# Other places for the first layer's side steps in a two-layer attention and expert kernel

**Trace summary.** The page is one execution under the profiler, slowest core; times in us unless marked ns, Lnnn a source line. Parts: engine busy times, 40 slices in busy tenths (PEclk is TensorE's granted clock), DMA queues, the critical chain, the costliest instruction groups (busy, mean ns, idle before and its releaser), DMA issues.

```text
span 1261.9 us, 22914 instructions
## 1 busy us (share of the span) xinstructions
PE 1040.7 (82%) x7482; PEld 552.9 (44%) x7482; DVE 782.5 (62%) x2431; ACT 649.6 (51%) x1253; POOL 574.4 (46%) x651
## 2 busy tenths in 40 slices
PE   3988589999889999869776876757999789889777
PEld 2622169533334343313232344425889445434433
DVE  5597453578787878786554754654444478667541
ACT  1205342576667666556454553434344467557466
POOL 5274400247373737378386684560000444535463
PEclk8658699999999999898787987777999899889789
DMA  5942257743232424123132140343888353344211
GB/s 141 239 129 59 72 169 205 213 110 86 50 84 52 93 44 93 35 58 80 25 89 75 41 100 23 82 115 106 241 243 248 86 121 87 92 95 116 47 52 43
DMA packets 122552, 130.53 MB, mean 103 GB/s; under 512 B 13968, under 2 KB 105424, under 8 KB 122224
## 3 DMA queue, kind: packets, MB, share of 16 engines
q1 hardware_dynamic: 115872, 116.09, 35.7%
q0 software_dynamic: 6144, 12.60, 4.0%
q10 hardware_dynamic: 432, 0.52, 0.2%
HBM read 83.13 MB, written 52.48 MB: 107 GB/s over the span
## 4 chain that ended last, share of the span: by engine, by line
PE 61%; DVE 17%; issue 8%; another core or an unknown queue 5%; ACT 4%; DMA 2%; POOL 2%; SPq 1%; POOLq 0%; DVEq 0%; ACTq 0%
PE ps_banks L582 8%; PE ps_banks L623 8%; DVE a_neg_max L876 8%; PE ps_banks L628 5%; PE ps_banks L589 5%; PE ps_banks L1784 5%; PE ps_banks L668 3%; PE ps_banks L726 3%; PE ps_banks L1797 2%; PE ps_banks L1539 2%; PE ps_banks L1525 2%; PE ps_banks L720 2%; PE ps_banks L634 2%; DVE a_masked L882 2%
## 5 line engine op out<-in xcount | busy, mean ns | idle before, releaser
L876 DVE TENSOR_REDUCE a_neg_max<-ps_banks 128x1 f32<-128x512 f32 x512 | 324.0, 682 | 101.8 <-PE ps_banks L589 75.8
L771 ACT ACTIVATE a_probs<-ps_banks 128x512 f32<-128x512 f32 x512 | 279.2, 599 | 161.5 <-PE ps_banks L582 131.9
L582 PE MATMUL ps_banks<-q_strip,k_strip 53*128 53x512 bf16 (+3 forms) x1024 | 285.4, 360 | 91.2 <-DVE a_neg_max L876 39.9
L589 PE MATMUL ps_banks<-k_strip,q_strip 51*128 51x512 bf16 (+3 forms) x1024 | 306.4, 371 | 18.4 <-DVE a_neg_max L876 13.5
L882 DVE CUSTOM_DVE_ANT_0 a_masked<-ps_banks,mask_wide 128x384 bf16<-128x384 f32 (+3 forms) x512 | 223.6, 486 | 145.7 <-PE ps_banks L589 80.4
L773 ACT ACTIVATE a_probs<-ps_banks 128x512 f32<-128x512 f32 x256 | 144.9, 599 | 136.3 <-PE ps_banks L540 86.4
L1059 POOL DMA_INDIRECT tokens<-made,at x96 | 93.2, 971 | 163.3 <-DMA made<-work 134.5
L582 PEld LDWEIGHTS ps_banks<-q_strip,k_strip 53*128 53x128 bf16 x1024 | 72.8, 96 | 182.6 <-issue 82.2
L623 PE MATMUL ps_banks<-a_probs,v_aug 128*32 128x512 f32 x1024 | 146.0, 644 | 0.5 <-ACT a_o_strip L778 0.2
L589 PEld LDWEIGHTS ps_banks<-k_strip,q_strip 51*128 51x128 bf16 x1024 | 75.1, 96 | 141.9 <-issue 56.5
L1021 POOL CAST a_q_parts<-a_q_whole 128x512 bf16<-128x512 f32 x16 | 9.8, 611 | 182.7 <-ACT a_q_whole L812 182.7
(11 more groups left out here) (258 smaller groups left out, 1715.7 us busy)
## 6 DMA issues: line engine op xcount, KB each, us to landing
work<-in_pack SPq DMA_DIRECT2D x40, 450.0 KB
q_rows<-a_q_parts SPq DMA_DIRECT2D x96, 128.0 KB
k_rows<-a_k_parts SPq DMA_DIRECT2D x96, 128.0 KB
q_strip<-q_rows SPq DMA_DIRECT2D x64, 192.0 KB
k_strip<-k_rows SPq DMA_DIRECT2D x64, 192.0 KB
work<-in_w SPq DMA_DIRECT2D x32, 256.0 KB, 3.1
sent<-in_zeros SPq DMA_DIRECT2D x14, 512.0 KB, 8.4
work<-sent SPq DMA_DIRECT2D x56, 128.0 KB, 3.3
```

The source lines that it names most:

```text
L582: mm = pe.matmul(sbank[:, at:at + hi - lo], k_now[rows(js, ROW_END), slot, kt * P:(kt + 1) * P], q_now[rows(js, ROW_END), slot, lo:hi], st ...
L589: mm = pe.matmul(mbank[:, at:at + hi - lo], q_next[rows(jm, ROW_SHIFT), slot, qt * P:(qt + 1) * P], k_next[rows(jm, ROW_SHIFT), slot, lo:h ...
L771: act.activation(probs[si // 4 % 2][:, si % 4, :], bank, ACT.Exp).then_inc(sems["probs"], 1)
L876: dve.tensor_reduce(neg_max[:, half, qt, hd:hd + 1], bank, AX.X, ALU.max, negate=True).then_inc(sems["max_out"], 1)
```

**Starting point.**

- median of 3: 1263.94 us
- profiled execution: 1263.75 us
- its span: 1261.9 us, 22914 instructions
- TensorE matmuls: busy 1040.7 us, 82% of the span, 7482 of them
- VectorE: 782.5 us, 62%
- ScalarE: 649.6 us, 51%
- GpSimd: 574.4 us, 46%
- chain of waits, by engine: TensorE 61%, VectorE 17%, issue 8%, ScalarE 4%

**Computes.**

```python
def reference(...):                      # x: [8, 512, 128] float32
    xn = _layernorm(x, axis=-1)
    s = _L0_attn_ref(xn, ...)            # two 64-wide attentions of 8 heads each, the second over a smoothed
                                         # sequence (holt), each with projection, residual and layer norm; then
                                         # layernorm(y + relu(y @ w_ff1.T + b_ff1) @ w_ff2.T + b_ff2)
    g = _silu(_L0_ffn_ref(xn, ...))      # 16 experts, one for each token, with a capacity
    x = x + s * g
    xn = _layernorm(x, axis=-1)
    s = _L1_attn_ref(xn, ...)            # causal, 16 heads of 8, with a bias by distance, and projection
    g = _silu(_L1_ffn_ref(xn, ...))      # 8 experts, the best 2 for each token
    return x + s * g
```

**Modification.** The first layer's steps get other places. Those with much work on VectorE or TensorE (normalisations, turned output, projection, residual, statistics, second feed-forward product, `ff1` in part) stand at even places, light ones at odd places. `LAST0` (pass 8) becomes the same table; `NEXT1` (pass 9) keeps only its four own steps. The routing steps in passes 5 and 7 move to fit. No instruction is added or removed within a step.

```diff
 MISC = {
-    0: {0: [("zTa", 2)], 1: [("ln3a", -2), ("zT", 2)], 2: [("shift", 0, 1)], 3: [("ln3b", -2), ("norm", -1, QT - 1)], 4: [("q", 2)],
-        5: [("onT", -1)], 6: [("k", 2)], 7: [("proj", -1)], 8: [("pmom", -1, 0), ("v", 1), ("load", 3)], 9: [("pmom", -1, 1), ("x2T", -2)],
-        10: [("ln1", -1), ("z", 1)], 11: [("logits", -2)], 12: [("gather", -1), ("norm", 0, 0)], 16: [("yT", -1), ("fetch", 2, 0)],
-        17: [("ff1", -1, 0)], 18: [("ff1", -1, 1)], 19: [("norm", 0, 1)], 20: [("ff1", -1, 2)], 21: [("ff1", -1, 3)],
-        22: [("shift", 1, 0)], 23: [("gate", -1), ("ff2a", -1)], 24: [("ff2", -1)], 25: [("tanh", -1), ("fmom", -1, 0)], 26: [("fmom", -1, 1)],
-        27: [("ln2", -1), ("norm", 0, 2), ("gz", -1)], 29: [("mix", -1)], 31: [("store", -1)]},
+    0: {0: [("zTa", 2)], 1: [("zT", 2)], 2: [("ln3a", -2), ("norm", -1, QT - 1)], 3: [("ln3b", -2), ("shift", 0, 1)], 4: [("onT", -1)],
+        5: [("q", 2)], 6: [("proj", -1)], 7: [("k", 2), ("pmom", -1, 0)], 8: [("v", 1), ("load", 3), ("pmom", -1, 1)], 9: [("ln1", -1)], 10: [("z", 1)],
+        11: [("x2T", -2), ("gather", -1)], 12: [("norm", 0, 0)], 13: [("logits", -2)], 15: [("yT", -1)], 16: [("fetch", 2, 0), ("ff1", -1, 0)],
+        17: [("ff1", -1, 1)], 18: [("ff1", -1, 2)], 19: [("shift", 1, 0)], 20: [("ff1", -1, 3)], 22: [("norm", 0, 1)], 23: [("gate", -1)], 24: [("ff2a", -1)],
+        25: [("tanh", -1)], 26: [("ff2", -1)], 27: [("fmom", -1, 0)], 28: [("norm", 0, 2), ("fmom", -1, 1), ("gz", -1)], 29: [("ln2", -1)],
+        30: [("mix", -1)], 31: [("store", -1)]},
     1: {0: [("zT", 2)], 2: [("shift", 0, 1)], 4: [("norm", -1, QT - 1)], 6: [("q", 2)], 8: [("k", 2)], 9: [("onT", -1)],
         11: [("v", 1)], 13: [("norm", 0, 0)], 15: [("proj", -1)], 18: [("fetch", 2, 0)], 19: [("shift", 1, 0)], 21: [("norm", 0, 1)],
         29: [("norm", 0, 2)]},
 }
 
-LAST0 = {
-    **MISC[0], 12: [("gather", -1)], 16: [("fetch", 2, 0)], 17: [("yT", -1)], 18: [("ff1", -1, 0)], 19: [("ff1", -1, 1)], 20: [("ff1", -1, 2)], 21: [("ff1", -1, 3)],
-    27: [("ln2", -1), ("gz", -1)], 29: [], 30: [("mix", -1)],
-}
-
-
-NEXT1 = {
-    **MISC[0], 1: [], 2: [("ln3a", -2)], 3: [("ln3b", -2)], 9: [], 11: [], 6: [("x2T", -2)], 7: [("logits", -2)],
-}
+LAST0 = MISC[0]
+
+
+NEXT1 = {2: [("ln3a", -2)], 3: [("ln3b", -2)], 6: [("x2T", -2)], 7: [("logits", -2)]}
...
-    NB - 3: routed(0, (13, 15, 18, 21), 25, 29, 30, 28, 31),
+    NB - 3: routed(0, (14, 16, 18, 20), 22, 28, 29, 30, 31),
     NB - 2: sends(0, *4 * (0,), *4 * (13,), *4 * (30,)),
-    NB - 1: merged(routed(1, (12, 13, 15, 16), 18, 21, 22, 23, 25), sends(12, *4 * (17,), *4 * (30,))),
+    NB - 1: merged(routed(1, (14, 15, 16, 17), 18, 21, 22, 23, 25), sends(12, *4 * (17,), *4 * (30,))),
```

**Effect.** Run time went up by 0.96%.

The kernel after takes 1276.71 us (median of 18), the one before 1263.3 us (median of 18 beside it). The ratio is 1.0096, with a 95% interval of 1.0074 to 1.0119: slower by about 13 us. The prediction was 1255 us, with 1236 to 1274 as its range. The ratio is the one on record and not the quotient of the two medians, which differs from it by up to 0.001, here and in the experiments.

What follows compares the result with a forecast made beforehand. TensorE was taken as the limit in the first layer's full passes. Of 36 us of waits at stake a quarter, 9 us, was expected back: 1264 - 9 = 1255 us, 8 in 10 between 1236 and 1274 us.

Steps and rivals of the forecast that it cites:

- the clock after 550 us: TensorE's clock of 0.83 to 0.90 after 550 us was said not to be touched by the change.
- Step 1: First layer's full passes, 250 to 500 us: of TensorE's 11.7 + 1.0 us idle on row maxima, a quarter returns.
- Step 2: Adding VectorE waits of 15.1 + 8.4 us from 510 to 850 us makes 36 us; 9 us return, giving 1255.
- Step 3: Mixed passes: shared places and moments only 12 units ahead could double 12.4 + 5.9 us of bank waits, giving 1282 us.
- Step 4: Before the q product, 12.4 us of waits for the turned output stay, though another product may show them.

**Why the prediction was wrong.**

**The main cause.** The kernel became slower (1276.71 us for 1263.3, ratio 1.0096) because the new places were also used in the passes at the border of the two layers. A pass is one batch's turn in the stream, 0 to 7 for the first layer and 8 to 15 for the second; the border is passes 5 to 8, where the routing, its transfers and the second layer's steps come in. With new places up to pass 5 alone, and in pass 5 the tail left as it was (tail: second feed-forward product, its moments, layer norm and mix, at places 23 to 30 of 32; front: all ahead of it), the kernel measured 1.0002 (0.9979 to 1.0024) of the one before, so elsewhere the new places cost nothing that these runs can show. The new tail of passes 6 to 8 alone measured 1.0042, their new front alone (with the routing steps of pass 7, which moved with it) 1.0047, and the new tail of pass 5 made the difference between 1.0041 and 1.0002. The three parts add to about 1.3%, and the whole costs 0.96%. A reason that the waits bear out is that a new tail ahead of a front of before puts the moments 5 places ahead of the statistics that wait for them, against 6 in the whole change, so the two tail figures are likely more than the tail's share there (the waits were 3.0, 2.9 and 4.8 us in passes 6 to 8, against 1.9, 0.7 and 4.1). And with the front new, putting back the tail of pass 5 beside those of passes 6 to 8 brought nothing (1.0048 against 1.0047). The intervals are 0.2 to 0.4% to either side, so the shares are rough.

**How the tail costs.** The moments of the feed-forward output moved from place 26 to 28, the layer norm from 27 to 29; the next pass's statistics stayed near the start (from place 1 to 2, in pass 9 at 2 as before). Between them GpSimd works for 10.4 us in the kernel after and 10.7 in the one before. VectorE's waits for it grew from 3.6 to 11.2 us over the kernel. Over the traces of all nine kernels these waits follow the distance between the moments and the statistics, in each pass by itself ("none" is none over 0.5 us):

| places between | wait (us) in pass 6 | pass 7 | pass 8 | pass 9 |
|---|---|---|---|---|
| 5 | 3.0, 3.0 | 1.5, 2.9 | 4.8, 4.8 | |
| 6 | 1.8, 1.9 | 0.7 | 4.1 | 4.5, 4.5, 4.5 |
| 7 | none | none | 2.1, 2.1, 2.1 | |
| 8 | none | none | 1.5, 1.5, 1.5 | 1.5, six times |

In pass 8 TensorE stood for 4.96 us, as the normalisation that frees its bank stood behind the statistics in VectorE's queue. The Trainium skill, "PSUM — Partial Sum Buffer", Engine vs sequencer instructions, says that the queues of ScalarE, VectorE and GpSimd are strict FIFO. By that statement one late operand holds up all that is queued behind it, and this trace agrees: the reciprocal began at 728.29, right after the statistics, with TensorE's transposes issued at 723.38. In pass 5 the routing's slot steps on GpSimd came ahead of the mix as well, which then ended 7.1 us into pass 6; the 5 to 6 us that pass 5 had gained were given back there and in the passes behind.

**The clock takes a second toll.** In passes 6 to 9 TensorE idled 9.3 us more and was busy 5.4 us more for the same work. The granted clock has two levels, full (2.4 GHz) and half (1.2 GHz), so the time at half is twice the length times the missing share: in pass 8, 2 x 0.16 x 74.1 = 23.7 us before, 2 x 0.21 x 79.9 = 33.6 us after, and over passes 6 to 9 about 105 and 126 us. It isn't a matter of one trace: over 20 executions the kernel after had a mean granted clock of 0.879, the one before 0.886 over 31. With the front alone new, 7.2 of the 9.6 us that passes 6 and 7 lost were such busy time. The Trainium skill, "TensorE: Matmul & The Clock Gate", HAM oscillation, puts the penalty at half of the throttled time. By that page the 21 us would be worth 10 us, an estimate; the rows show 5.4, so the measurement decides. The prediction had said that the clock after 550 us isn't touched; that missed too.

**Step 1 of the prediction: of the time that TensorE waits for row maxima in the full passes, 12.7 us, a quarter goes.** Nearly so, and cancelled. In passes 1 to 4 those waits fell from 12.4 + 1.0 to 10.1 + 1.0 us, but 4.5 us of waits for the copied sums came in for them, because the normalisation moved one place nearer to that copy. Idle time there was 22.2 us before and 22.9 after. A step moved away from one neighbour is moved toward another.

**Step 2: with the waits of the passes behind, 9 us back out of 36, and so 1255 us.** This is the step that failed, and it failed between the waits and the time. The waits of the score and max matmuls for row maxima did fall by about a quarter, from 31.8 to 23.3 us in passes 1 to 8, 8.5 us in these two traces. In sum none of it came back as time. In passes 5 to 8 these waits fell by 6.2 us, and still TensorE's idle time grew from 69.7 to 72.5 us, its busy time from 237.5 to 240.6 and their length from 307.2 to 313.1, as waits for other engines came in their place. The forecast put these other waits and the clock at no change. It also took the waits from 510 to 850 us as one pool, though they sit in passes with a different length of unit, other steps and more work on GpSimd (busy 193 of 307 us in passes 5 to 8, 131 of 249 in 1 to 4), and 5.8 of the 36 us stood in pass 9, whose places the change leaves as they were. In pass 5 the forecast's way held: its waits for row maxima fell by 4.5 us, from 10.6 to 6.1, and it gained 6.0; passes 6 to 9 lost 14.7.

**Step 3: the way to slower.** It named both places where something happened, the products that share a place in the mixed passes and the moments standing 12 units ahead of the next statistics in place of 14, but priced them together as a doubling of 18.3 us of TensorE's waits for the bank, 1282 us. That the forecast's way to slower comes close to the 1276.71 us is luck: those waits, for the turned output and for the normalised rows, didn't double (12.4 us became 11.1 and 4.2 at two products, 5.9 became 6.9), and what held VectorE up was GpSimd's chain, which had no price at all. The chain was there to be read in the trace of before: 10.7 us of GpSimd, ending at 718.83, with VectorE already waiting 2.1 us for it at the start of pass 8. A chain that is already late by 2.1 us can't be begun later for free.

**Step 4: the 12.4 us before the q product stay and may show elsewhere.** About right in size. TensorE's wait there for the turned output became one of 11.1 us for the residual of the projection, which now stands just ahead of q. But the reading as a wait for one operand was only half right: in 9.0 of the 12.4 us before, and in about 5.6 of the 10.3 us that passes 6 and 7 hold of it after, VectorE and ScalarE stood still too.

**What stays open.** Single traces differ by some us in passes where nothing was changed: passes 14 and 15 up to the last exponential took 88.0 us before, 90.2 after, 93.3 with only the front of passes 6 to 8 put back. The 4.1 us that the start lost in the one trace of after are not put down to the change: five other kernels with the same places there reached pass 1 at 231.3 to 234.2 us, the one before at 231.5, the one after at 235.6. How the front of passes 6 to 8 costs, about half of the loss, is seen only as waits moved to other products and a lower clock.

**What to carry to other kernels.**

Before a step on a busy side chain is moved later, add up that chain on its own engine to its next consumer, for each kind of pass, and look whether the consumer waits already; a 2 us wait before is the sign that the chain has no slack. One placement for all passes is only as good as in its worst pass: places that are free in the uniform passes cost about 0.4% for the tail and 0.5% for the front, each by itself, in the three passes at the border of the layers. A gain read from a wait total should be split by pass first, since a pool of waits doesn't move together. And fewer waits of one kind are not yet less time: here 8.5 us of them went and the kernel became 13 us slower, so the idle time of the whole pass is what to forecast.

**What the hardware showed that was not expected.**

In passes 6 to 9 of both kernels TensorE, VectorE and ScalarE sometimes stop together for 2 to 7 us while GpSimd is issuing, or has just issued, one of its trains of 8 to 16 indirect DMAs, 1.27 us apart; one such stop before:

```profile
642.00:646.00 4.00, 0.00 (x0) 0.00 (x0) 0.00 (x0) 0.00 (x0) 3.05 (x5) 1.00 0.71 174
```

Only GpSimd works in it. Added up, the stretches of over 0.5 us in which none of the three works are 42.8 us before and 42.4 us after in passes 6 to 9, so they don't explain the difference; in the traces of the other kernels they are 31.9 to 39.1 us. Two of them after, 3.1 us from 724.0 and 2.2 us from 805.5, hold no indirect DMA: they are the waits for GpSimd's mix described above. What causes the others was not tried. They do change how a wait is read: when a stop falls on a product, the view names the operand that came last, and moving the product gives the wait another name without shortening it.
